# Norm products moved to ScalarE and GpSimd, top-4 weights and slots with fewer VectorE operations

## The edit

The first norm's centre and shift, and the second norm's product, become ScalarE activations with a scale and a bias. GpSimd works out the bias, minus the mean times the inverse deviation. The second norm's scale and shift by the condition are applied twice: on ScalarE as h's transpose is copied from PSUM for the router, and on GpSimd on the row form that is stored. The exponentials of the top-4 are written to their final place on ScalarE with the negated maximum as bias, and all of them are divided once, after attention. The expert's base is added by a matmul of ones with base/128, and the slots are formed from PSUM and written as integers by the reduction. The assumed durations in `jobs()` change with it, so the planned order of all engines does too.

```diff
 jobs():
-            add("POOL", ("rstd", b, c), key, 180, [("stats", b, c)])
+            add("POOL", ("rstd", b, c), key, 230, [("stats", b, c)])
...
-            add("DVE", ("center", b, t), key, 32, [("rstd", b, t // CH), later(at, *z_free)])
+            add("ACT", ("center", b, t), key, 33, [("rstd", b, t // CH), later(at, *z_free)])
-            add("DVE", ("shift", b, t), key, 64, [("turn z", b, t), later(at, *hf_free)])
+            add("ACT", ("shift", b, t), key, 50, [("turn z", b, t), later(at, *hf_free)])
...
-            add("POOL", ("rstd2", b, t), key, 160, [("stats2", b, t)])
-            add("DVE", ("norm2", b, t), key, 80, [("rstd2", b, t), ("mod", b), later(at >= 2, "store h", *two), later(at >= 2, "turn h", *two)])
-            add("SP", ("store h", b, t), key, 30, [("norm2", b, t)], 180)
+            add("POOL", ("rstd2", b, t), key, 130, [("stats2", b, t)])
+            add("ACT", ("norm2", b, t), key, 33, [("rstd2", b, t), later(at >= 2, "store h", *two), later(at >= 2, "turn h", *two)])
...
-            add("ACT", ("copy h", b, t), lazy, 30, [("turn h", b, t)])
-            add("PE", ("logits", b, t), lazy, 60, [("copy h", b, t), later(at, "weights", *one), later(at, "slots", *one)])
-            add("DVE", ("top", b, t), lazy, 90, [("logits", b, t)])
-            add("DVE", ("hot", b, t), lazy, 80, [("top", b, t)])
-            add("ACT", ("weigh", b, t), lazy, 30, [("top", b, t)])
-            add("DVE", ("weights", b, t), lazy, 30, [("weigh", b, t)])
-            add("PE", ("rank", b, t), lazy, 20, [("hot", b, t)])
-            add("DVE", ("slots", b, t), lazy, 110, [("rank", b, t)])
+            add("ACT", ("copy h", b, t), lazy, 50, [("turn h", b, t)])
+            add("POOL", ("shift2", b, t), lazy, 150, [("turn h", b, t), ("mod", b)])
+            add("SP", ("store h", b, t), lazy, 30, [("shift2", b, t)], 180)
+            add("PE", ("logits", b, t), lazy, 60, [("copy h", b, t), later(at, "weigh", *one), later(at, "slots", *one)])
+            add("DVE", ("top", b, t), lazy, 80, [("logits", b, t)])
+            add("DVE", ("hot", b, t), lazy, 75, [("top", b, t)])
+            add("ACT", ("weigh", b, t), lazy, 65, [("top", b, t)])
+            add("PE", ("rank", b, t), lazy, 25, [("hot", b, t)])
+            add("DVE", ("slots", b, t), lazy, 80, [("rank", b, t)])
 TensorE, fill_rank:
                 pe.matmul(into, ones[:], runsum[:], start=True, stop=False)
+                pe.matmul(into, ones[:], ebase_b[:], start=False, stop=False)
                 pe.matmul(into, tri_sb[:], mask[:], start=False, stop=True).then_inc(rank_filled, 1)
 ScalarE:
+            def center(b, t):
+                ...
+                act.activation(z[:], xacc[:, t, :], ACT.Identity, bias=rstd[:, 2, t:t + 1], scale=rstd[:, 1, t:t + 1]).then_inc(z_done, 1)
+            def shift(b, t):
+                ...
+                for k in range(KD):
+                    last = act.activation(hf[:, k, :], bank("turn z", b, t)[:, k * P:(k + 1) * P], ACT.Identity,
+                                          bias=modp[:, 0, k, b:b + 1], scale=modp[:, 1, k, b:b + 1])
+            def norm2(b, t):
+                ...
+                act.activation(hrow[:, t % 2], ysum[:, t, :], ACT.Identity, bias=rstd2[:, t % 2, 3:4], scale=rstd2[:, t % 2, 1:2]).then_inc(norm_done, 1)
 copy_h:
-                act.copy(hcol[:].rearrange("p k c -> p (k c)"), bank("turn h", b, t)[:, 0:D]).then_inc(h_copied, 1)
+                for k in range(KD):
+                    last = act.activation(hcol[:, k, :], bank("turn h", b, t)[:, k * P:(k + 1) * P], ACT.Identity,
+                                          bias=modp[:, 3, k, b:b + 1], scale=modp[:, 4, k, b:b + 1])
 weigh:
-                act.activation(e4[:], diff[:], ACT.Exp, accum_out=esum[:, 0:1]).then_inc(weighed, 1)
+                act.activation(negtop[:], top[:, 0:1], ACT.Copy, scale=-1.0).then_inc(weighed, 1)
+                act.wait_ge(weighed, 2 * at + 1)
+                act.activation(w4_all[:, at, :], top[:, 0:TOPK], ACT.Exp, bias=negtop[:], accum_out=esum[:, at:at + 1]).then_inc(weighed, 1)
 VectorE, norm2, set_weights, center and shift are gone; find_top, set_hot, set_slots:
-                dve.tensor_scalar(diff[:], top[:, 0:TOPK], top[:, 0:1], None, ALU.subtract).then_inc(top_steps, 1)
...
-                dve.tensor_copy(at_all[:, at, :], top_at[:, 0:TOPK]).then_inc(hot_steps, 1)
...
-                dve.tensor_tensor(slot[:], bank("rank", b, t)[:, 0:E], ebase_sb[:], ALU.add).then_inc(slot_steps, 1)
...
-                dve.tensor_reduce(slot_f[:], slots[:], AX_X, ALU.add).then_inc(slot_steps, 1)
-                dve.wait_ge(slot_steps, 5 * at + 3)
-                dve.tensor_copy(slot_all[:, at, :], slot_f[:]).then_inc(slot_steps, 1)
+                    dve.tensor_reduce(slot_all[:, at, :], slots[:], AX_X, ALU.add).then_inc(slot_steps, 1)
 after attention:
+            placed(dve.reciprocal(esum[:], esum[:]))
+            placed(dve.tensor_tensor(w, w, esum[:].rearrange("p (t o) -> p t o", o=1).broadcast_to([P, B * T, TOPK]), ALU.mult))
 GpSimd, row_rstd2 (row_rstd likewise):
+                pool.tensor_tensor(r[:, 2:3], mv2[:, t % 2, 0:1], minus[:, 0:1], ALU.mult).then_inc(rstd2_steps, 1)
...
+                pool.tensor_tensor(r[:, 3:4], r[:, 2:3], r[:, 1:2], ALU.mult).then_inc(rstd2_done, 1)
+            def shift2(b, t):
+                ...
+                pool.tensor_tensor(hrow[:, t % 2], hrow[:, t % 2], mod[:, 1, :], ALU.mult).then_inc(shift_steps, 1)
+                pool.wait_ge(shift_steps, 2 * at + 1)
+                pool.tensor_tensor(hrow[:, t % 2], hrow[:, t % 2], mod[:, 0, :], ALU.add).then_inc(shift_steps, 1)
```

More of the change, by code:

```diff
@@ L326, in attention @@
         mv2 = sb("mv2", [P, 2, 2])
-        rstd2 = sb("rstd2", [P, 2, 2])
+        rstd2 = sb("rstd2", [P, 2, 4])
         logits = sb("logits", [P, E])
         top = sb("top", [P, 8])
[L330 to L333, removed]
+        esum = sb("esum", [P, B * T])
+        negtop = sb("negtop", [P, 1])
+        ebase_b = sb("ebase_b", [P, E], BF16)
         hot = sb("hot", [P, TOPK, E])
         mask = sb("mask", [P, E], BF16)
-        slot = sb("slot", [P, E])
         slots = sb("slots", [P, TOPK, E])
-        slot_f = sb("slot_f", [P, TOPK])
         causal_sb = sb("causal_sb", [P, P], BF16)
@@ L344, in attention @@
         mv = sb("mv", [P, T, 2])
-        rstd = sb("rstd", [P, 2, T])
+        rstd = sb("rstd", [P, 3, T])
         mhalf = sb("mhalf", [P, T])
         eps = sb("eps", [P, T])
+        minus = sb("minus", [P, T])
         mark = sb("mark", [P, 1])
@@ L372, in attention @@
         rstd2_steps = sem("rstd2_steps")
-        norm_steps = sem("norm_steps")
+        rstd2_done = sem("rstd2_done")
+        norm_done = sem("norm_done")
+        shift_steps = sem("shift_steps")
         h_turned = sem("h_turned")
@@ L651, in fill_rank @@
                 at = b * T + t
-                pe.wait_ge(hot_steps, 3 * (at + 1))
+                pe.wait_ge(hot_steps, 2 * (at + 1))
                 if at:
-                    pe.wait_ge(slot_steps, 5 * at)
+                    pe.wait_ge(slot_steps, 3 * at)
                 bank_free("rank", b, t)
@@ L732, in out_high @@
                 act.copy(o_r[:, 0, :], o_ps[:, :]).then_inc(ohi_done, 1)
+            def center(b, t):
+                act.wait_ge(rstd_done, b * 2 + t // CH + 1)
+                if b * T + t:
+                    act.wait_ge(zt_filled, b * T + t)
+                act.activation(z[:], xacc[:, t, :], ACT.Identity, bias=rstd[:, 2, t:t + 1], scale=rstd[:, 1, t:t + 1]).then_inc(z_done, 1)
+            def shift(b, t):
+                act.wait_ge(zt_filled, b * T + t + 1)
+                if b * T + t:
+                    act.wait_ge(hlo_done, b * T + t)
+                for k in range(KD):
+                    last = act.activation(hf[:, k, :], bank("turn z", b, t)[:, k * P:(k + 1) * P], ACT.Identity,
+                                          bias=modp[:, 0, k, b:b + 1], scale=modp[:, 1, k, b:b + 1])
+                last.then_inc(zt_emptied, 1)
             def shift_high(b, t):
@@ L738, in shift_high @@
                 act.copy(ht[:, 0, :, t * P:(t + 1) * P], hf[:]).then_inc(hhi_done, 1)
+            def norm2(b, t):
+                at = b * T + t
+                act.wait_ge(rstd2_done, at + 1)
+                if at >= 2:
+                    act.wait_ge(h_stored[t % 2], 16 * (at // 2))
+                    act.wait_ge(h_turned, at - 1)
+                act.activation(hrow[:, t % 2], ysum[:, t, :], ACT.Identity, bias=rstd2[:, t % 2, 3:4], scale=rstd2[:, t % 2, 1:2]).then_inc(norm_done, 1)
             def copy_h(b, t):
@@ L744, in copy_h @@
                     act.wait_ge(logits_filled, at)
[L745 removed]
+                for k in range(KD):
+                    last = act.activation(hcol[:, k, :], bank("turn h", b, t)[:, k * P:(k + 1) * P], ACT.Identity,
```

(59 more changed lines are left out.)

61 lines of the change are left out of this document (25 added, 36 removed).

## The computation

```python
mod = (_silu(L0_c) @ L0_wmod).reshape(4, 6, 1, -1)
sa, ca, ga, sb, cb, gb = (mod[:, k] for k in range(6))      # ga, gb kept at least 0.25 from zero
h = _layernorm(x) * (1 + ca) + sa
x = x + ga * attention(h)         # rotary, causal softmax, head scale, output projection
h = _layernorm(x) * (1 + cb) + sb
...
logits = h @ router_w.T
probs = softmax(logits)
rw, sel = top_k(probs, 4)
rw = rw / sum(rw)
# each expert e: out += w_tok * ((silu(h @ gw.T) * (h @ uw.T)) @ dw.T)
x = x + gb * out
```

## Baseline

| what | value |
|---|---|
| time, median of 3 runs | 2399.62 us (2399.54 to 2400.05) |
| the profiled execution | 2399.8 us, span 2397.6 us |
| busy in the span: TensorE, VectorE, ScalarE, GpSimd | 1992.7, 1661.1, 1153.4, 1148.2 us |
| TensorE busy in 100 to 540, 540 to 1000, 1000 to 1460, 1460 to 1860 us | 422.50, 436.27, 435.02, 382.22 us |
| VectorE busy in the same stretches | 338.36, 359.98, 356.52, 303.31 us |
| TensorE and VectorE busy in 1860 to 1960 us | 42.73 and 42.00 us |
| TensorE's granted clock in the four stretches, and in 1860 to 1960 us | 0.98, 0.99, 0.99, 0.99, and 0.71 |
| VectorE, diff L898; weights L915 and L913; index cast L903; slot cast L927; base L920, 32 each | 14.5; 13.8 and 4.9; 9.1; 8.1; 5.8 us |
| GpSimd, a 128x256 float32 product L1041 | 745 ns |

### Profiler output for the unedited kernel

The page is one execution under the profiler, slowest core; times in us unless marked ns, Lnnn a source line. Parts: engine busy times, 40 slices in busy tenths (PEclk is TensorE's granted clock), DMA queues, the critical chain, the costliest instruction groups (busy, mean ns, idle before and its releaser), DMA issues. The chain is left out here.

```text
span 2397.6 us, 41188 instructions
## 1 busy us (share of the span) xinstructions
PE 1992.7 (83%) x11973; PEld 1670.7 (70%) x11974; DVE 1661.1 (69%) x3502; ACT 1153.4 (48%) x2699; POOL 1148.2 (48%) x1207
## 2 busy tenths in 40 slices
PE   4599999988999998899999988999998549998000
PEld 3488888777888887778888777888886447776000
DVE  4477777897777789877777887777778624433666
ACT  1256665555566564555566544565564224444000
POOL 0534343666233356644353666243345345553776
PEclk8699999999999999999999999999999879999555
DMA  8321221223121213121221212121213165556443
GB/s 307 91 65 30 66 76 23 89 49 91 27 71 23 71 41 97 28 86 32 67 76 23 80 40 69 50 68 26 67 36 87 48 164 163 162 162 152 147 144 116
DMA packets 131875, 198.24 MB, mean 83 GB/s; under 512 B 43156, under 2 KB 94228, under 8 KB 126744
## 3 DMA queue, kind: packets, MB, share of 16 engines
q1 hardware_dynamic: 90760, 127.84, 18.7%
q0 software_dynamic: 17920, 37.84, 6.2%
q10 hardware_dynamic: 23024, 30.41, 4.0%
HBM read 109.43 MB, written 44.65 MB: 64 GB/s over the span
## 5 line engine op out<-in xcount | busy, mean ns | idle before, releaser
L718 ACT ACTIVATE room_probs<-s_ps,negmax 128x896 f32<-128x896 f32 (+7 forms) x512 | 380.8, 745 | 268.3 <-DVE negmax L807 265.0
L1010 POOL TENSOR_TENSOR room_plain<-room_plain 128x512 f32<-128x512 f32 x160 | 206.7, 1292 | 582.5 <-DMA room_plain<-room_plain 580.6
L813 DVE TENSOR_TENSOR pt<-ring,pt 128x512 fp32r<-128x512 f32 x576 | 388.4, 685 | 117.8 <-ACT pt L726 115.3
L726 ACT CAST pt<-ring 128x512 fp32r<-128x512 f32 x576 | 332.6, 588 | 220.1 <-PE ring L602 119.8
L807 DVE TENSOR_REDUCE negmax<-s_ps 128x1 f32<-128x896 f32 (+7 forms) x512 | 379.0, 750 | 50.7 <-PE s_ps L593 48.7
L602 PE MATMUL ring<-ident_sb,room_probs 128*128 128x128 f32 x2304 | 334.3, 277 | 9.5 <-DVE ysum L841 4.5
L534 PE MATMUL s_ps<-kbuf,qbuf 128*128 128x512 f32 (+3 forms) x768 | 294.4, 383 | 27.1 <-POOL qbuf L1023 19.9
L602 PEld LDWEIGHTS ring<-ident_sb,room_probs 128*128 128x128 f32 x2304 | 269.6, 142 | 48.8 <-DVE ysum L841 11.5
L534 PE MATMUL o_ps<-pt,vbuf 128*128 128x512 f32 x576 | 258.5, 449 | 19.1 <-DVE pt L813 18.1
L536 PE MATMUL s_ps<-kbuf,qbuf 128*128 128x512 f32 (+3 forms) x768 | 268.0, 349 | 0.0
L535 PE MATMUL s_ps<-kbuf,qbuf 128*128 128x512 f32 (+3 forms) x768 | 267.1, 348 | 0.0
(11 more groups left out here) (187 smaller groups left out, 4555.2 us busy)
## 6 DMA issues: line engine op xcount, KB each, us to landing
room_plain<-room_plain SPq DMA_DIRECT2D x320, 128.0 KB, 2.3
wbuf<-wsplit SPq DMA_DIRECT2D x15, 1536.0 KB, 7.0
ydram<-y ACTq DMA_DIRECT2D x80, 256.0 KB, 2.6
wobuf<-wosplit SPq DMA_DIRECT2D x15, 1024.0 KB, 9.5
room_plain<-in_L_attn_x_dram SPq DMA_DIRECT2D x8, 512.0 KB, 4.2
xagain<-in_L_attn_x_dram SPq DMA_DIRECT2D x32, 128.0 KB, 2.3
h<-hrow SPq DMA_DIRECT2D x32, 128.0 KB, 1.8
x<-ysum SPq DMA_DIRECT2D x8, 512.0 KB, 4.2
```

The source lines that it names most:

```text
L718: act.activation(turned_from(n, h, 0, w), scored(s, 0, w), ACT.Exp, bias=negmax[:, s % 8:s % 8 + 1], scale=1.0, accum_out=lsum[:, n % 4, h ...
L726: act.copy(pt[:, a % 2, 0, :], bank("turn", n, j)).then_inc(pthi_done, 1)
L813: dve.tensor_tensor(pt[:, a % 2, 1, :], bank("turn", n, j), f32(pt[:, a % 2, 0, :]), ALU.subtract).then_inc(pt_emptied, 1)
L1010: pool.tensor_tensor(swapped[:, r % 2, :], swapped[:, r % 2, :], sin_sb[:, c * CW:(c + 1) * CW], ALU.mult).then_inc(sin_done, 1)
```

## On the chip

Faster: a run takes 1.7% less time than it did.

The changed kernel takes 2360.86 us (median of 4 runs, 2354.01 to 2362.26), against 2399.84 us for the kernel before in the same comparison: a ratio of 0.9827, 95% interval 0.9802 to 0.9851, so 1.7% faster. The profiled execution took 2354.01 us, the shortest of the four, and has a span of 2352.1 us; the two profiles therefore differ by 45.5 us, where the medians differ by 39.0 us.

What follows compares the result with a forecast made beforehand. The prediction took TensorE, busy 1676 of 1760 us, as the bound, leaving 84 us idle to win. Gains of 10 us there, 3 us at attention's end and 2 us at the start made 15 us: 2385 us, range 2368 to 2402.

Steps and rivals of the forecast that it cites:

- TensorE's idle time of 84 us between 100 and 1860 us is all that can be won, and 10 us of it come back: TensorE, 100 to 1860 us: unloading other engines can win only 84 us idle; 10 us return, at batch ends and starts.
- the norms' 91 us are the larger part, the small operations the lesser: VectorE: the two norms' products take 91 us off it, difference, casts, reciprocal, weight product and base addition 56 us more.
- most of ScalarE's added work fits into its idle time: ScalarE: 1.7 us a tile, 55 us in 32 tiles, mostly fits 220 us idle before the casts of the probabilities.
- the start gains 2 us: Start: eight tiles are centred and shifted with less work on VectorE, gaining 2 us.
- 3 us at the end of attention, as the last norm no longer queues behind VectorE: End of attention: a norm operation, cast and base addition leave a serial chain, the norm skips VectorE's queue; 3 us gained.
- The way to slower: ScalarE's fixed order: norms or shifts waiting for GpSimd delay exponentials and casts, 0.5 us in 64 places, about 2415 us; slower 0.13.

## Looking back

### Why the prediction was wrong

The forecast was 2385 us, 2368 to 2402, a gain of 15 us; measured were 2360.86 us, a gain of 39 us (ratio 0.9827, 0.9802 to 0.9851). The direction was right, the size was not: the term of 10 us for idle time given back around the batch boundaries was far too small. The terms below are measured between the two profiles, whose spans differ by 45.5 us.

**The main cause.** VectorE has too much to do at the batch boundaries, where the second norms and the top-4 of one batch's last attention steps meet the first norms and projections of the next, and TensorE waits there for results that stand behind that work. In the three stretches around these boundaries and in the last five attention steps together, its waits for VectorE summed to 62.6 us before and 32.6 us after. Most of the gain came from six small operations of the top-4 and slot part that each of the 32 row tiles no longer does on VectorE (a difference, two casts, a reciprocal, a weight product, an addition of the base; 56 us in sum). With them taken out and the order of all engines' steps left exactly as it was, the kernel took 0.9879 of the time before (0.9857 to 0.9901), 29 of the 41.5 us that the ratio of the whole change is worth on 2399.84 us, and TensorE's waits for VectorE in the same four stretches were 40.0 us (the sums of waits are from single profiles, taken on different chips). With six such operations put back on VectorE at a place where nothing reads them, it took 1.0058 (1.0038 to 1.0079), with 77.1 us of these waits. The planned order that the shorter top-4 part brings gave a further 0.3%: with the old operations in that order the kernel took 0.9968 (0.9956 to 0.9981), and with both norms still on VectorE, the six operations out and that order, 0.9851.

**Step "TensorE's idle time of 84 us between 100 and 1860 us is all that can be won, and 10 us of it come back".** This is the step that failed, in its size and in its reasoning. The three batch boundaries alone became 39.2 us shorter (510.3 to 471.1 us), where 10 us were given. The idle time was spread as a mean over long stretches, in which VectorE looked 76 to 78% busy. Cut at the batch boundaries the same trace has VectorE busy for 154.33 of 176.90 us, 149.72 of 171.20, 137.81 of 162.20 and 76.63 of 93.60 us, 86% in all, and TensorE idle for 78.7 us there. After, those four stretches are 51.3 us shorter (603.9 and 552.6 us), with VectorE busy for 424.9 instead of 518.5 us. The idle time that went is 30.6 us (78.7 to 48.1). The other 20.7 us came out of TensorE's busy time, 525.2 to 504.5 us for about the same number of matmuls (3115 and 3130): their mean busy time went from 169 to 161 ns, and the granted clock of the four stretches rose from 0.97, 0.97, 0.97 and 0.95 of the full 2.4 GHz to 0.98, 1.00, 0.99 and 0.98. The gain stayed below the 84 us, but idle time alone does not bound it: busy time shrank too. How much of that was the clock and how much waiting inside the modelled ends of the matmuls was not separated.

**Step "the norms' 91 us are the larger part, the small operations the lesser".** The sum named both, 147 us in all, but gave the small ones no term of their own beyond a share of the 3 us at the end of attention. Of the 147 us, 115.8 came off VectorE's busy time. Of the worth it was the other way round. With both norms back on VectorE the kernel still took 0.9851 (0.9833 to 0.9868); moving them adds 0.24%, with overlapping intervals, though it frees 46 us of VectorE's time in the four boundary stretches (471.3 and 424.9 us). Why they bring so little is open. ScalarE's added time is ruled out: unread operations of their shapes on ScalarE left the ratio at 0.9851. Unread operations of their shapes on VectorE in the changed kernel cost 1.56% (0.9983), so added VectorE time still costs there; but this is more than the norms themselves cost, in a planned order that was not made for them, so it doesn't price the norms. What was not tried by itself is GpSimd's share (a 256-wide product and sum for the stored rows, 743 and 735 ns a tile, and the bias) and the longer way of the norm over GpSimd and ScalarE, on which the second norm's product waited 18.1 us in all, 16 times, for GpSimd's bias.

**Step "most of ScalarE's added work fits into its idle time".** Right, and shown. Unread operations of the norms' shapes made ScalarE 54.5 us busier, and the ratio stayed at 0.9851. The amount was too low: the centre and the norm took 608 and 601 ns, not the 376 ns of a copy, and ScalarE's busy time rose by 70.8 us, not 55.

**Step "the start gains 2 us".** Wrong in sign: the first attention output is copied at 127.1 instead of 121.0 us. Unread ScalarE operations of the norms' shapes moved that point from 123.4 to 128.0 us in the kernel that keeps its norms on VectorE, so ScalarE's added work can account for most of it. The 11.6 us that VectorE had less to do there (54.59 and 42.95 us) bought nothing. TensorE's granted clock over the start was 0.73, 0.77 before.

**Step "3 us at the end of attention, as the last norm no longer queues behind VectorE".** The size was too small and the reason wrong. The last five attention steps took 81.50 instead of 93.60 us; with both norms on VectorE and the six operations out they took 83.5 us, so moving the norms brought little of it. TensorE's wait of 11.0 us for the last tile's second norm comes behind these steps, from 1898.1 to 1909.1 us, and outside the 100 to 1860 us to which the forecast counted it. VectorE had no queue there (timeline of the kernel before: start, us, instruction, idle before):

```profile
1903.92 0.96 POOL L1070 DMA_INDIRECT idtab<-tok,slot_all  x1 [0.30 <-issue]
1904.90 0.73 POOL L1041 TENSOR_TENSOR ysum<-ysum,mod 128x256 f32<-128x256 f32 x1
1905.72 0.72 POOL L1043 TENSOR_TENSOR ysum<-ysum,xagain 128x256 f32<-128x256 f32 x1
...
1906.47 0.43 DVE L872 BATCH_NORM_STATS2 stats<-ysum 128x6 f32<-128x256 f32 x1 [6.15 <-POOL ysum L1043]
```

It sat idle 6.15 us for the last tile's residual sum, which stood in GpSimd's order behind the four scatters of the tile before (1900.14 to 1904.88 us). In the changed kernel the sum stands ahead of those scatters (1855.80 and 1859.06 us), and the wait is 2.6 us. With the second norm back on VectorE, alone or with the first, the wait was still 10.4 and 10.5 us; with the first norm alone back it was 2.6 us. The first expert's gather then began 46.6 instead of 50.2 us after the last attention output, near the 3 us, but the whole of what follows that output was only 1.4 us shorter (503.2 and 501.8 us).

**The way to slower** (a norm or shift that waits in ScalarE's fixed order for GpSimd's power holds up the exponentials and casts; 0.5 us in 64 places, which makes 2417 us, not the 2415 given) did not come as a loss. Such waits are there, 18.1 us in 16 second norms, but ScalarE's idle time before the casts of the probabilities was 220.1 us and is 219.0 us, and before the exponentials it fell from 268.3 to 222.8 us.

### What to carry to other kernels

Cut the trace at the same pieces of work before reading shares: here VectorE was 73% busy in the long stretches and 86% at the batch boundaries and the end, where 93.6 of the 115.8 us were freed and all of the gain lay, while 11.6 us freed at the start brought nothing. In such a stretch look at the small operations as well as the wide ones: taking six operations on 1 to 32 elements for each tile off VectorE brought more (0.9879 of the time before) than moving the five that work through 128 or 256 to other engines (from 0.9851 to 0.9827). To learn whether an operation costs by its result being late or by the engine's time, put it back where nothing reads it, and keep the order of the other steps fixed so that a new plan is not mistaken for the saving. Before putting a long wait down to an engine's queue, read what that engine did meanwhile: here it sat idle behind GpSimd's scatters.

### What the runs showed of the hardware

A VectorE operation on four elements can last five times its usual time beside GpSimd's work. In the kernel before, the 4-wide difference took 208 ns at the shortest, 214 ns at the median and 1112 ns at the longest, and at the first batch boundary it averaged 515 ns. The longest one ended at 455.64 us, GpSimd's 512-wide product beside it at 455.62 us. The first norm's centre took 384 ns at the shortest and 1517 ns at the longest. The timeline of the kernel before (start, us, instruction) has such a case:

```profile
88.22 1.29 POOL L1010 TENSOR_TENSOR room_plain<-room_plain 128x512 f32<-128x512 f32 x1 [6.70 <-DMA room_plain<-room_plain]
88.46 0.69 DVE L791 TENSOR_TENSOR vbuf<-ring,vbuf 128x512 fp32r<-128x512 f32 x1 [2.54 <-ACT vbuf L695]
89.59 1.52 DVE L856 TENSOR_SCALAR z<-room_plain,mv,rstd 128x256 f32<-128x256 f32 x1 [0.44 <-PE ring L632]
89.67 1.29 POOL L1017 TENSOR_TENSOR rot<-rot,room_plain 128x512 f32<-128x512 f32 x1
```

The centre, from SBUF to SBUF, ends at 91.11 us, just after GpSimd's 1.29 us sum at 90.96 us. The next two centres do the same: 1.38 us, ending at 94.39 (GpSimd at 94.24), and 0.78 us, ending at 97.07 (GpSimd at 96.93). One that ran at 76.06 us with GpSimd idle took 0.41 us, while the 512-wide subtraction that reads PSUM took its usual 0.69 us beside GpSimd's product. On ScalarE the same centre took 596 to 639 ns in all its 32 instances. The Trainium skill, page "SBUF — State Buffer", section "SBUF: two separate sides", says that VectorE's two-port or two-input SBUF operations and GpSimd's lock one pair of ports against each other for a whole instruction, while ScalarE has its own; for two inputs it says this only where GpSimd's operation reads SBUF. The trace agrees with such a lock in that the stretched centres end 0.14 to 0.15 us after GpSimd's operation, and ScalarE's centre isn't stretched; it does not show which engine had the ports first, since the 1517 ns centre began 0.08 us before the sum, and a profile's spans on GpSimd are rough. That this made the small operations as dear as they were is in line with their means, but was not tested by itself.

An activation with a scale and a bias for each partition took longer than a plain one of the same width from the same memory: 608 ns for 256 columns from SBUF, and 410 ns for the cast of the shifted rows, also 256 columns from SBUF (its output is float32r).
